# Dispatch to the experts on four row tiles of 32 tokens in fp32, into a group-major dispT

## The chip, the cores and the metric

One core of a Trainium2 chip runs the whole kernel. The metric is the device time of one execution in microseconds, the median over the runs. The core has a matrix engine (TensorE, PE in the rows, with its weight loads as PEld), VectorE (DVE), ScalarE (ACT), GpSimd (POOL), and a queue (SP) that here only issues DMAs. Each engine runs its own instruction stream; they meet at semaphores.

## What is computed

```python
h = einsum('bhid,oi,od->bho', x, weighted_sum, weight)     # x: 4 x 512 x 256 x 4
h = h + windowed_attention(layernorm(h))                   # 16 heads, 13 neighbours
x2 = layernorm(h)                                          # 4 x 512 x 256
grouped = x2.reshape(4, 16, 32, 256)                       # groups of t = 32 tokens
logits = einsum('bgtd,des->bgtes', grouped, controller) + tie   # 32 x 4 experts
perm = (logits == max(logits, axis=t))                     # one token per group and expert
dispatched = einsum('bgtd,bgtes->bgesd', grouped, perm)
inner = relu(einsum('bgesd,desf->bgesf', dispatched, f1) + bias)   # f = 32
intermediate = einsum('bgesf,esfd->bgesd', inner, f2)
h = h + einsum('bgesd,bgtes->bgtd', intermediate, perm)
```

There are 2048 tokens, in 16 tiles of 128 (four tiles a batch), 64 groups of 32 tokens (four a tile) and 128 experts. Everything is float32; products that need it are made of float32 operands split in a high and a low part (type fp32r in the rows).

## The kernel before

The four batches pass through the same stages: token product, first norm, projections, attention (scores, softmax, values, output projection), residual, second norm, transposes of the normalised rows `xn2`, routing. The batches are pipelined in a loop, so that late stages of a batch stand beside early ones of the next; behind the loop the end of batch 3 is written out straight. Each engine's order is written by hand. All results of TensorE go through eight PSUM banks, and a pair of semaphores per bank, `filled[k]` and `copied[k]`, with job numbers counted, orders the engines: `room(k, job)` (L342) makes TensorE wait until the bank's earlier results have been taken.

**Routing** of a batch: `turn_xn` (L389) transposes four tiles of `xn2` (8 transposes), ACT and DVE split them (`take_xn`, L691 and L887), `route` (L453) makes six matmuls with the controller, DVE adds the ties (`route_ties`, L943), takes the maximum over the 32 tokens (L950) and compares (`route_pick`, L952). The result `permT` has the experts on the partitions and tokens along them; it holds ones and zeros.

**Dispatch** comes behind the loop, for all 16 tiles t, and is spread over what is left of batch 3. For one tile:
- POOL casts the tile of `xn2` to fp32r, `x_cur_high` (`high_part`, L1203), and DVE subtracts it from `xn2` into `x_cur_low` (L1069);
- PE transposes the tile's 128 columns of `permT` into bank t%2 (`turn_perm`), and DVE multiplies it with `quarter` into `perm_bd` (L1074), which is 128 tokens x 512: four blocks of 128 experts, block c holding the rows of group c alone and zeros elsewhere;
- PE makes four matmuls of 128x512 (L554, L555): for each half of the 256 channels, the high and the low part as weights and `perm_bd` moving, into banks 4+2*(t%2) and the next, so that two tiles are in flight;
- ACT copies both banks (L801) into `dispT`, whose free axes are half, expert, group.

**Feed-forward**: four rounds of f1 (L586), each 64 matmuls of 64 columns on four column tiles of TensorE; the moving operand is `dispT[:, k, expert, :]`, 64 neighbouring numbers. The weights of rounds 0 and 1 (`f1_early`) are loaded before; those of f2 (`f2_sb`, L328) are loaded when the last value product is done, and those of rounds 2 and 3 (`f1_late`) when `permT` of the last batch is complete, all by the SP queue. ACT casts f2 in four pieces (`f2_highs`, L813), the first two over the place of `xn2`, so it first waits for the dispatch to be done with it; DVE makes the low parts 0 and 1 of f2 (L649) and POOL 2 and 3. DVE adds the bias to f1's results (L1109), ACT and DVE make the high and low parts of `inner` (L822, L1100), and PE runs the f2 products (L361) for eight steps u, transposes, and combines with `permT` (L622).

## Time and profile before

| | |
|---|---|
| median of 3 runs | 312.96 us (312.54 to 313.1) |
| span of the profiled execution | 312.5 us |
| PE busy | 261.3 us, 84% |
| DVE busy | 225.1 us, 72% |
| ACT busy | 148.8 us, 48% |
| POOL busy | 76.2 us, 24% |

The page gives for the profiled execution its span from the first to the last instruction and no other time; the span stands 0.46 us below the median of the runs. The dispatch runs from about 209 to 235 us of the span, f1 from 235.7 to 249.2 us, then come f2 and the combination. An engine's busy time is no measure of what it costs: the rows below show for a stretch who waited for whom. In "idle before <-releaser", the releaser is what the engine's wait ended on.

### The profile page before, as it was taken

Reading aid. Unit: us, or ns where it says so; the run is one execution under the profiler, and the core shown is the slowest. Engines: PE = TensorE matmul, PEld = TensorE weight load, DVE = VectorE, ACT = ScalarE, POOL = GpSimd, SP = SyncE. Lnnn points to the kernel's source line nnn. Section 1 sums busy time; section 2 is a strip of 40 time slices with the busy share of each in tenths; the row PEclk is TensorE's granted clock in tenths of the full one; section 3 lists DMA queues with packets and bytes.
Section 4 is the critical chain, followed back from the end, with each engine's and each line's share of the span. In section 5 each row is a group of like instructions: output and inputs, shape, how many; then the busy total and the mean of one; then the engine's idle time right before and its main releaser. Section 6 shows DMA issues by size and latency. Waiting matters only on the chain.

```text
span 312.5 us, 7844 instructions
## 1 busy us (share of the span) xinstructions
PE 261.3 (84%) x3049; PEld 221.6 (71%) x3049; DVE 225.1 (72%) x444; ACT 148.8 (48%) x256; POOL 76.2 (24%) x84
## 2 busy tenths in 40 slices
PE   4994039999999999999999996887996479887996
PEld 4894027999778898787997784655666469775663
DVE  5646960577856777847787568678986999996674
ACT  3433013245526345344444363416698647994332
POOL 0004930112431123511123413333242560000000
PEclk9999557999999999999999999699999978999999
DMA  7920171594004952034607049059991000000222
GB/s 225 228 55 4 67 268 30 135 208 182 2 15 120 144 192 67 0 67 123 78 0 234 34 112 154 6 109 193 190 291 33 4 0 2 2 0 19 84 86 84
DMA packets 42679, 30.06 MB, mean 96 GB/s; under 512 B 25216, under 2 KB 39584, under 8 KB 42656
## 3 DMA queue, kind: packets, MB, share of 16 engines
q1 hardware_dynamic: 42656, 29.74, 38.9%
q8 instruction: 16, 0.26, 0.3%
q14 instruction: 7, 0.06, 0.1%
HBM read 23.34 MB, written 4.33 MB: 89 GB/s over the span
## 4 chain that ended last, share of the span: by engine, by line
PE 69%; DVE 15%; issue 7%; ACT 7%; POOL 1%; DMA 1%; SPq 0%; ACTq 0%; DVEq 0%
PE bank L361 30%; PE bank L351 18%; PE bank L437 6%; PE bank L419 4%; DVE q_scale L993 3%; PE bank L450 3%; PE bank L622 3%; ACT inner_high L822 3%; PE bank L586 3%; DVE xn L876 2%; DVE interT L659 2%; ACT interT L659 2%; DVE xnT_low L851 1%; DVE perm_bd L1074 1%; PE bank L554 1%
## 5 line engine op out<-in xcount | busy, mean ns | idle before, releaser
L1165 POOL TENSOR_TENSOR score<-score,row_max 128x512 f32<-128x512 f32 x16 | 16.8, 1051 | 79.3 <-DVE row_max L905 79.3
L851 DVE TENSOR_TENSOR xT_low<-bank,xT_high 128x512 fp32r<-128x512 f32 x32 | 20.8, 687 | 12.2 <-ACT xT_high L679 12.1
L679 ACT CAST xT_high<-bank 128x512 fp32r<-128x512 f32 x32 | 17.7, 593 | 14.3 <-PE bank L351 14.3
L351 PE MATMUL bank<-ident,xn 128*128 128x128 f32 x64 | 9.8, 299 | 16.2 <-DVE xn L876 15.9
L1100 DVE SCALAR_TENSOR_TENSOR inner_low<-innerT,inner_high 32x256 fp32r<-32x256 f32 x32 | 21.9, 683 | 0.9
L801 ACT COPY dispT<-bank 128x512 f32 (+1 forms) x32 | 16.9, 590 | 9.7 <-PE bank L555 9.7
L351 PEld LDWEIGHTS bank<-ident,xn 128*128 128x128 f32 x64 | 7.5, 151 | 18.2 <-DVE xn L876 17.1
L679 ACT CAST xnT_high<-bank 128x512 fp32r<-128x512 f32 x16 | 8.8, 588 | 23.7 <-PE bank L351 23.5
L437 PE MATMUL bank<-v_bd,probT 128*32 128x128 f32 x512 | 18.6, 290 | 1.4 <-issue 1.4
L1156 POOL TENSOR_TENSOR rstd<-var_eps,minus_half 128x4 f32<-128x4 f32 x8 | 8.2, 1031 | 46.0 <-DVE var_eps L870 45.7
L351 PEld LDWEIGHTS bank<-ident,interT 128*128 128x128 f32 x128 | 13.7, 141 | 8.0 <-issue 8.0
L361 PE MATMUL bank<-inner_high,f_low 128*128 128x256 f32 x64 | 19.3, 302 | 0.0
L700 ACT COPY h<-bank 128x256 f32<-128x256 f32 x16 | 6.0, 373 | 27.9 <-DVE stat L861 27.9
L351 PE MATMUL bank<-ident,x_sb 128*128 128x128 f32 x128 | 18.5, 286 | 0.8 <-DVE xT_low L851 0.6
L361 PE MATMUL bank<-w_tok_high,xT_high 128*128 128x256 f32 x128 | 19.1, 292 | 0.0
L351 PE MATMUL bank<-ident,interT 128*128 128x128 f32 x128 | 17.2, 279 | 2.1 <-DVE interT L659 2.1
L659 ACT COPY interT<-bank 128x512 f32<-128x512 f32 x16 | 16.3, 1138 | 4.7 <-PE bank L361 4.5
L894 DVE TENSOR_TENSOR v_sb<-bank,v_bias 128x256 f32<-128x256 f32 x16 | 6.5, 422 | 16.2 <-PE bank L361 16.2
L361 PE MATMUL bank<-w_tok_low,xT_high 128*128 128x256 f32 x128 | 18.0, 283 | 0.0
L361 PE MATMUL bank<-w_tok_high,xT_low 128*128 128x256 f32 x128 | 18.0, 283 | 0.0
L450 PE MATMUL bank<-w_proj,attT 128*128 128x256 f32 x64 | 16.8, 385 | 1.0 <-DVE h L931 1.0
L437 PEld LDWEIGHTS bank<-v_bd,probT 128*32 128x32 f32 x512 | 14.1, 116 | 4.6 <-issue 4.1
(123 smaller groups left out, 723.7 us busy)
## 6 DMA issues: line engine op xcount, KB each, us to landing
x_sb<-x SPq DMA_DIRECT2D x16, 512.0 KB, 4.5
f_sb<-L_ffn_f SPq DMA_DIRECT2D x4, 1024.0 KB, 14.9
v_bd<-v_scratch SPq DMA_DIRECT2D x16, 240.0 KB, 4.0
k_bd<-kT SPq DMA_DIRECT2D x16, 128.0 KB, 2.4
v_scratch<-v_sb SPq DMA_DIRECT2D x4, 512.0 KB, 2.9
f_early<-L_ffn_f SPq DMA_DIRECT2D x4, 512.0 KB, 6.6
f_late<-L_ffn_f SPq DMA_DIRECT2D x4, 512.0 KB, 6.9
out<-y_sb SPq DMA_DIRECT2D x16, 128.0 KB, 1.7
```

Of the source, the lines that this page charges most:

```text
L351: last = nc.tensor.transpose(bank[i][0:m, n:n + k], s, ident[0:k, 0:k])
L361: last = nc.tensor.matmul(out, lhs, rhs, start=(n == 0), stop=(n == len(passes) - 1))
L419: last = nc.tensor.matmul(bank[4 + t][32 * c:32 * c + 32, n * P:(n + 1) * P], q_eo[:, half, blk, :, :].rearrange("p a q -> p (a q)"), k_bd ...
L437: last = nc.tensor.matmul(bank[4 + t][32 * c:32 * c + 32, n * P:(n + 1) * P], probT[:, t % 2, n, 32 * c:32 * c + 32], v_bd[:, blk, :, half ...
L450: last = nc.tensor.matmul(bank[3][:, 0:C], attT[:, t % 2, a, :], w_proj[:, a, :], start=(a == 0), stop=(a == 1))
L586: last = nc.tensor.matmul(bank[4 + s][32 * j:32 * j + 32, g * NG:(g + 1) * NG], (f1_early, f1_late)[rnd // 2][:, s, k, j, g * FF:(g + 1) * ...
L659: copy(dst, src).then_inc(copied[s], 1)
L679: nc.scalar.copy(dst, bank[i][:, :]).then_inc(high_done[i] if done is None else done, 1)
L801: nc.scalar.copy(dispT[:, half, :, groups], bank[k].rearrange("p (c e) -> p e c", c=4)).then_inc(copied[k], 1)
L851: nc.vector.tensor_tensor(dst, bank[i][:, :], high_part.bitcast(F32), ALU.subtract).then_inc(copied[i], 1)
L1100: nc.vector.scalar_tensor_tensor(out=inner_low[place_j], in0=innerT[rows, 4 * u:4 * u + 4, :], scalar=0.0, in1=inner_high[place_j].bitcast ...
L1165: nc.gpsimd.tensor_tensor(rows, rows, row_max[:, t, :].unsqueeze(2).broadcast_to([P, 16, KEYS]), ALU.subtract).then_inc(shifted, 1)
```

## The change

Three things change together.

1. **The matmuls.** One of them now covers one group instead of a tile: its weights are 32 tokens x 128 channels of `xn2` as it stands, in fp32 and unsplit, its moving operand the 32 rows of that group in `perm` (128 experts). With `tile_position=(32 * c, 0)` group c of a tile runs on rows 32c to 32c+31 of the array. A pair of tiles is one unit: 16 matmuls, row tile c always into bank 4+c (the eighth pair into banks 0 to 3), and all four banks must be free before a pair begins.
2. **The operands.** `x_cur_high`, `x_cur_low` and `perm_bd` are gone, with POOL's casts and DVE's L1069 and L1074 of before. In their place PE transposes `permT` a batch at a time (4 transposes) and DVE copies the bank once into `perm` (`take_perm`, L1069 of the new file, 128x512).
3. **The result.** `dispT` is now half, group, expert. A copy of a bank writes runs of 128 neighbouring numbers (L672, `take_dispatched`), and ACT takes three of a pair's four banks, DVE the fourth (of the last two pairs, two each). f1 reads `dispT[:, k, :, expert]`: 64 numbers that lie 128 numbers apart.

The waits follow: f1, ACT's `f2_highs` and POOL's memset of `inner_low` also wait for banks 0 to 3.

```diff
-        dispT = place("dispT", 2, EXPERTS, NG)
-        x_cur_from = at[0]
-        x_cur_high, x_cur_low = (place(f"x_cur_{n}", 4, C, dt=F32R) for n in ("high", "low"))
-        perm_bd = place("perm_bd", 2, 4, P, dt=F32R)
+        dispT = place("dispT", 2, NG, EXPERTS)
+        perm_from = at[0]
+        perm = place("perm", NT, EXPERTS)
...
+        PERM_BANK = (0, 1, 3, 1)
...
+        def pair_banks(i):
+            return [(4 + c, ENDW + i) for c in range(4)] if i < 7 else [(c, LAST_PAIR[c]) for c in range(4)]
...
             out_proj(0, L2, L3)
+            pe.wait_ge(perm_done, 1)
+            turn4(PERM_BANK[0], PERM_JOB[0], [permT[:, t * P:(t + 1) * P] for t in range(TILES)])
             values(3, 3, L01, LW)
...
-            def dispatch(t):
-                pe.wait_ge(copied[t % 2], perm_job(t) + 1)
-                pe.wait_ge(cur_ready, t + 1)
-                for half in range(2):
-                    k = 4 + 2 * (t % 2) + half
-                    room(k, ENDW + t // 2)
-                    cols = slice(half * P, (half + 1) * P)
-
-                    nc.tensor.matmul(bank[k][:, :], x_cur_high[:, t % 4, cols], perm_bd[:, t % 2, :, :], start=True, stop=False)
-                    nc.tensor.matmul(bank[k][:, :], x_cur_low[:, t % 4, cols], perm_bd[:, t % 2, :, :],
-                                     start=False, stop=True).then_inc(filled[k], 1)
...
+            def dispatch(i):
+                if i == 0:
+                    pe.wait_ge(xn2_kept, BATCH - 1)
+                if i % 2 == 0:
+                    pe.wait_ge(copied[PERM_BANK[i // 2]], PERM_JOB[i // 2] + 1)
+                for k, job in pair_banks(i):
+                    room(k, job)
+                for t in (2 * i, 2 * i + 1):
+                    for half in range(2):
+                        at_col = (t % 2) * C + half * P
+                        for c, (k, job) in enumerate(pair_banks(i)):
+                            rows = slice(32 * c, 32 * c + 32)
+                            last = nc.tensor.matmul(bank[k][:, at_col:at_col + P], xn2[rows, t, half * P:(half + 1) * P],
+                                                    perm[rows, t, :], start=True, stop=True, tile_position=(32 * c, 0))
+                            if t % 2 == 1 and half == 1:
+                                last.then_inc(filled[k], 1)
...
-                                                    dispT[:, k, 32 * j + 8 * rnd + g, :],
+                                                    dispT[:, k, :, 32 * j + 8 * rnd + g],
...
+        def take_dispatched(eng, copy, i, rows):
+            for c in rows:
+                k, job = pair_banks(i)[c]
+                eng.wait_ge(filled[k], job + 1)
+                copy(dispT[:, :, 8 * i + c:8 * i + 8:4, :].rearrange("p h s e -> p s h e"),
+                     bank[k].rearrange("p (s h e) -> p s h e", s=2, h=2)).then_inc(copied[k], 1)
...
-            with act.Fori(2, NT // 2) as i2:
-                for s in range(2):
-                    take_dispatched(s, i2, bass.ds(8 * i2 + 4 * s, 4))
+            for i in range(3, 6):
+                take_dispatched(act, nc.scalar.copy, i, (0, 1, 2))
+            for i in (6, 7):
+                take_dispatched(act, nc.scalar.copy, i, (0, 1))
...
+            def take_perm(b):
+                k = PERM_BANK[b]
+                dve.wait_ge(filled[k], PERM_JOB[b] + 1)
+                nc.vector.tensor_copy(flat(perm[:, 4 * b:4 * b + 4, :]), bank[k][:, :]).then_inc(copied[k], 1)
```

**Order on PE, around the output projections of batch 3.** `k_bd`, `v_bd` and `w_proj` belong to the attention, `ident` marks a transpose, `att` and `permT` are what is turned, `xn_53` is `xn2`. Before:

```order
L437 MATMUL bank<-v_bd,probT 32x128 x16
L351 MATMUL bank<-ident,att 128x128 x2
L450 MATMUL bank<-w_proj,attT 128x256 x2
L351 MATMUL bank<-ident,permT 128x128
L351 MATMUL bank<-ident,att 128x128 x2
L450 MATMUL bank<-w_proj,attT 128x256 x2
L351 MATMUL bank<-ident,permT 128x128
L450 MATMUL bank<-w_proj,attT 128x256 x2
L554 MATMUL bank<-perm_bd,x_cur_high 128x512
L555 MATMUL bank<-perm_bd,x_cur_low 128x512
```

The same stretch of the changed kernel:

```order
L352 MATMUL bank<-ident,permT 128x128 x4
L438 MATMUL bank<-v_bd,probT 32x128 x16
L352 MATMUL bank<-ident,att 128x128 x2
L451 MATMUL bank<-w_proj,attT 128x256 x2
L352 MATMUL bank<-ident,permT 128x128 x4
L352 MATMUL bank<-ident,att 128x128 x2
L451 MATMUL bank<-w_proj,attT 128x256 x2
L560 MATMUL bank<-perm,xn_53 128x128 x16
L451 MATMUL bank<-w_proj,attT 128x256 x2
L560 MATMUL bank<-perm,xn_53 128x128 x16
```

Four transposes of `permT` now stand ahead of the last value products and four ahead of the last transposes of `att`, and a pair's 16 dispatch matmuls stand ahead of the last output projection.

**Order on DVE, around the second norm of batch 3.** `stat`, `mean_var` and `var_eps` lead to the norm, which is the row that writes `xn_53`. Before:

```order
L933 BN_STATS stat_90<-h 128x6
L866 MEMSET var_eps_94 128x4
L868 BN_AGGR mean_var_92<-stat_90 128x2 x4
L870 TENSOR_TENSOR var_eps_94<-mean_var_92,var_eps_94 128x4
L1069 TENSOR_TENSOR x_cur_low<-xn_53,x_cur_high 128x256
L1074 TENSOR_TENSOR perm_bd<-bank,quarter 128x512
L876 TENSOR_SCALAR xn_53<-h,mean_var_92,rstd_96 128x256 x4
```

and after:

```order
L945 BN_STATS stat_90<-h 128x6
L672 COPY dispT<-bank 128x2x2x128
L878 MEMSET var_eps_94 128x4
L880 BN_AGGR mean_var_92<-stat_90 128x2 x4
L882 TENSOR_TENSOR var_eps_94<-mean_var_92,var_eps_94 128x4
L672 COPY dispT<-bank 128x2x2x128
L1069 COPY perm<-bank 128x512
L888 TENSOR_SCALAR xn_53<-h,mean_var_92,rstd_96 128x256 x4
```

A copy of the first pair now stands ahead of the variance, and a copy of the second pair and the copy of batch 2's choices stand ahead of the norm.

**Order on DVE, in the routing of batch 3.** Before, a tile's two operands stand between each two of its steps:

```order
L945 TENSOR_TENSOR logit<-bank,tie 128x512
L1069 TENSOR_TENSOR x_cur_low<-xn_53,x_cur_high 128x256
L1074 TENSOR_TENSOR perm_bd<-bank,quarter 128x512
L950 TENSOR_REDUCE gmax<-logit 128x16
L1069 TENSOR_TENSOR x_cur_low<-xn_53,x_cur_high 128x256
L1074 TENSOR_TENSOR perm_bd<-bank,quarter 128x512
L954 TENSOR_TENSOR permT<-logit,gmax 128x512
```

and after:

```order
L672 COPY dispT<-bank 128x2x2x128
L957 TENSOR_TENSOR logit<-bank,tie 128x512
L962 TENSOR_REDUCE gmax<-logit 128x16
L966 TENSOR_TENSOR permT<-logit,gmax 128x512
L672 COPY dispT<-bank 128x2x2x128
L1069 COPY perm<-bank 128x512
L672 COPY dispT<-bank 128x2x2x128 x5
```

The three steps of the routing follow one another, and behind them stand the copies of pairs 4 to 7.

## Rows read from the trace of the kernel before

**Rows 1.** The page: busy time by engine, and shares of the chain that ended last.

```profile
PE 261.3 (84%) x3049; PEld 221.6 (71%) x3049; DVE 225.1 (72%) x444; ACT 148.8 (48%) x256; POOL 76.2 (24%) x84
...
PE 69%; DVE 15%; issue 7%; ACT 7%; POOL 1%; DMA 1%; SPq 0%; ACTq 0%; DVEq 0%
```

**Rows 2.** Windows: length, busy PE, PEld, DVE, ACT, POOL, granted clock, DMA share, GB/s.

```profile
230.00:235.00 5.00, 4.59 (x21) 3.11 (x19) 3.28 (x7) 5.00 (x11) 2.42 (x3) 1.00 1.07 342
249.20:252.50 3.30, 3.30 (x23) 3.27 (x16) 3.27 (x2) 1.07 (x1) 3.30 (x2) 0.50 0.02 5
```

**Rows 3.** Groups by shape, 205 to 236 us: busy, mean ns, idle before and releaser.

```profile
L554 PE MATMUL bank<-perm_bd,x_cur_high 128*128 128x512 f32 x32 | 14.2, 443 | 1.3 <-DVE perm_bd L1074 1.3
L801 ACT COPY dispT<-bank 128x512 f32 x24 | 12.6, 590 | 3.7 <-PE bank L555 3.7
L555 PE MATMUL bank<-perm_bd,x_cur_low 128*128 128x512 f32 x32 | 12.6, 394 | 0.0
L1074 DVE TENSOR_TENSOR perm_bd<-bank,quarter 128x512 fp32r<-128x512 f32 x16 | 11.0, 685 | 0.8 <-PE bank L351 0.6
L1069 DVE TENSOR_TENSOR x_cur_low<-xn,x_cur_high 128x256 fp32r<-128x256 f32 x16 | 6.7, 418 | 0.0
```

**Rows 4.** Timeline, second norm and routing of batch 3: start, duration, engine, instruction.

```profile
212.98 1.12 POOL L1156 TENSOR_TENSOR rstd<-var_eps,minus_half 128x4 f32<-128x4 f32 x1 [4.48 <-DVE var_eps L870]
214.14 1.60 DVE L876 TENSOR_SCALAR xn<-h,mean_var,rstd 128x256 f32<-128x256 f32 x4 [0.30 <-POOL rstd L1156]
...
222.24 0.68 DVE L945 TENSOR_TENSOR logit<-bank,tie 128x512 f32<-128x512 f32 x1
223.81 0.67 DVE L950 TENSOR_REDUCE gmax<-logit 128x16 f32<-128x512 f32 x1
225.33 0.81 DVE L954 TENSOR_TENSOR permT<-logit,gmax 128x512 f32<-128x512 f32 x1
```

**Rows 5.** Timeline, end of the dispatch: ACT, then PE's last dispatch matmul.

```profile
227.99 7.33 ACT L801 COPY dispT<-bank 128x512 f32 x14 [0.59 <-PE bank L555]
235.21 3.72 ACT L813 CAST f_high_a<-f_sb 128x2048 fp32r<-128x2048 f32 x2
...
234.19 0.40 PE L555 MATMUL bank<-perm_bd,x_cur_low 128*128 128x512 f32 x1
```

**Rows 6.** Timeline, fp32 matmuls on column tiles, transposes, and the transposes' weight loads (PEld).

```profile
204.98 1.08 PE L437 MATMUL bank<-v_bd,probT 128*32 128x128 f32 x32
...
286.46 1.09 PE L351 MATMUL bank<-ident,interT 128*128 128x128 f32 x8
...
203.74 0.20 PEld L351 LDWEIGHTS bank<-ident,att 128*128 128x128 f32 x2 [0.28 <-POOL att L1172]
...
211.89 0.14 PEld L351 LDWEIGHTS bank<-ident,permT 128*128 128x128 f32 x1
```

**Rows 7.** Timeline behind the dispatch: PE's f1, POOL's and DVE's low parts.

```profile
235.68 3.22 PE L586 MATMUL bank<-dispT,f_early 128*32 128x64 f32 x216 [1.09 <-ACT dispT L801]
240.28 0.77 PE L586 MATMUL bank<-dispT,f_early 128*32 128x64 f32 x40 [1.38 <-issue]
244.28 1.99 PE L586 MATMUL bank<-dispT,f_late 128*32 128x64 f32 x127 [2.00 <-issue]
245.63 9.23 POOL L649 TENSOR_TENSOR f_low<-f_sb,f_high_b 128x2048 fp32r<-128x2048 f32 x2 [9.09 <-ACT f_high_b L813]
245.72 10.32 DVE L1100 SCALAR_TENSOR_TENSOR inner_low<-innerT,inner_high 32x256 fp32r<-32x256 f32 x4
256.10 0.58 PE L361 MATMUL bank<-inner_high,f_high_a 128*128 128x256 f32 x1 [2.25 <-DVE inner_low L1100]
```

**Rows 8.** DMA: instruction packets of the whole span, and of 232.9 to 233.1 us.

```profile
q8 instruction: 16, 0.26, 0.3%
q8 instruction: 1, 0.02, 35.0%
```

**Rows 9.** DMA issues of the page: f2's weights, KB each, us to landing.

```profile
f_sb<-L_ffn_f SPq DMA_DIRECT2D x4, 1024.0 KB, 14.9
```

118 lines of the change are left out of this document (46 added, 72 removed).

## The prediction

> **What bounds the kernel now.** I read the page's chain by engine first [rows 1]: PE holds 69% of it, and "issue" (an engine that waits for nothing the profile shows) 7%. But the share is a mean over the kernel. The change touches 209 to 249 us, so I went by windows, groups and timeline there. In the dispatch PE is busy 4.59 of 5 us at full clock, and so is ACT, 5.00 [rows 2]. The groups [rows 3] say what they do: PE 64 matmuls of 128x512, DVE a pair of operands for each of 16 tiles, ACT 32 copies (the rows show 24; eight more stand in a second form). At the end 14 of ACT's copies run without a gap in 7.33 us, one per 0.52 us, and PE's last matmul starts at 234.19 us [rows 5]. So the tail of the dispatch is a triple tie: per tile ACT needs 1.05 us, PE for four matmuls and a transpose 1.04 us, and DVE for its two operands about the same.
>
> How much of that tail can go depends on when it may start: it is fed by batch 3's routing, a chain through DVE and POOL. Its rows are [rows 4]: power 212.98, norm 214.14, then transposes and six controller matmuls, ties 222.24, maximum 223.81, pick 225.33 to 226.14 us. The last three start 1.57 and 1.52 us apart though they last 0.68, 0.67 and 0.81 us: DVE makes a tile's operands between each two, 0.9 us of other work.
>
> Then who waits for the end of the dispatch? ACT's casts of f2 start at 235.21, in the same moment as its last copy ends, PE's f1 at 235.68 [rows 5, 7]. The casts release the rest: POOL's two low parts, 9.23 us, start at 245.63 and keep DVE's low parts of inner at 10.32 us for four; only when these are done does PE go on with the second f2 step, 256.10 us [rows 7]. That is 20.9 us after the casts' start, a distance made of ACT's, DVE's and POOL's work that the change leaves alone. So the span follows the casts' start one for one, as long as f1 keeps up.
>
> **The matmuls.** Removed: 64 of 128x512. They run at 0.232 us each (the four of a tile start 0.24, 0.23, 0.23 apart), 14.9 us, plus 16 single transposes. Added: 8 pairs of 16 fp32 matmuls of 128 moving columns. The trace has no row tile. It has column tiles in fp32: 32 records of 128 columns in 1.08 us, of which 0.27 is the last one's way through [rows 6], so four per 0.109 us. An fp32 matmul leaves two records; the same ratio gives 8 x 0.109 = 0.87 us a pair. With about 0.35 us for two changes of tiling and the first one's way through I take 1.2 us a pair, 9.8 us for eight instead of 14.9. Below that, nothing; above, see rival A. The four transposes of a batch come to 0.82 us + way through, from eight records in 1.09 us [rows 6].
>
> **DVE.** Removed: 16 x (0.685 + 0.418) = 17.7 us [rows 3]. Added: four perm copies and ten bank copies of 128x512, at what another PSUM operation of that size takes, 0.69 us (L1074), of which 0.60 counts in a row: 14 x 0.6 = 8.4 us. **POOL** loses 16 casts, which were off the path. **ACT** has 22 copies in place of 32, 0.59 us alone and 0.52 in a row [rows 3, 5].
>
> **The new limit of a pair.** All four banks must be free before a pair starts, so PE and ACT alternate instead of overlapping: PE 1.2 us, then ACT three copies 1.64 us, and two hand-overs of about 0.1 us: 3.0 us a pair, against 2.1 us for two tiles before. Eight pairs so would last 24 us; what saves the change is that pairs 0 to 4 lie where PE waits for DVE and POOL anyway, and that pair 7 has its own banks. I put the order together from the trace's times.
>
> *Ahead of the norm.* Four transposes go ahead of the last value products: +0.5 us on everything behind. Pair 0 goes ahead of the last output projection: +1.2 us less the wait that PE has there for `att`. On DVE a copy of pair 0 ahead of the variance, of pair 1 and perm's of batch 2 ahead of the norm take the place of three tiles' operands. Last residual done 212.65, variance 213.8, power 215.0, but pair 1 ends only at 214.5, its copy at 215.2, perm 215.8; norm 215.8 to 217.4 us. That is 1.7 us later than now.
>
> *Routing.* Pair 2 is done at 217.5, the transposes at 218.6. On ACT pair 2's three copies stand ahead of the casts of these: 219.2, casts to 220.3, low parts to 221.0; pair 3 on PE meanwhile; controller matmuls 221.1 to 222.7, now 218.82 to 220.45: 2.2 us late. Ties start 222.75. Here the operands between are gone: steps of 0.6, 0.6 and 0.81 us and two short waits of 0.1 give the pick's end at 225.0, **1.1 us earlier** than 226.14.
>
> *Tail.* Pair 4 (PE 222.4 to 223.6) is copied at 225.3. The transposes of batch 3's choices run from 225.1, and the copy to `perm` is done at 226.35. Pair 5 still belongs to batch 2: 225.75 to 226.95, copied at 228.65. Pair 6 then runs to 229.95, pair 7 to 231.0 in its own banks; ACT's last copy ends at 232.15 us, DVE's at 232.5. Against 235.21 the casts begin **3.1 us earlier**; f1, which waits for both engines, at 232.6 instead of 235.68.
>
> **Behind the dispatch.** f1 reads 64 numbers 512 bytes apart instead of neighbours. It leaves 512 records as before. What limits f1 today is not the read: 216 records last 3.22 us, so all 512 are some 7 us of work, yet f1 takes 13.5 us, since PE stands 1.38 and 2.00 us with "issue" as the cause, and 2.3 us once more [rows 7]. I take these for instruction supply: q8 brings the code in packets, 16 in the whole span, 0.26 MB, one of them at 233 us, just ahead of f1 [rows 8]. The weights of f2 (14.9 us to landing) and f1 compete with them, 342 GB/s at 230 to 235 us [rows 9, 2]. I let the gaps stay as they are. The third round of f1 ends 40 records into the row at 244.28, just ahead of DVE's low parts at 245.72, which POOL's 9.23 us beside them stretch; so a later f1 is partly covered, and I give it 1 us of room. Edits with no price: POOL's memset and added waits on banks 0 to 3 end with the same copies; `f1_late` starts with the pick, 1.1 us earlier, and is late for nothing.
>
> The clock: PE ran at full clock through the dispatch (1.00) and at the lower level, 0.50, from 249.2 to 252.5 us after f1's stands [rows 2]. PE is less busy in the new dispatch; a drop there costs each pair up to 0.9 us (rival C).
>
> Sum: 312.5 - 3.1 = 309.4 us span; the median stands 0.46 above the span: **309.9 us**. Its own range: copies at 0.52 or 0.59 (22 copies, the last 13 on the path: up to +0.9), 0.35 us of overhead per pair at 0.2 or 0.5 (three pairs on the path: -0.5, +0.5): 308.8 to 311.0.
>
> **Rival A, slower: the weight loads come one after another.** Each row tile needs all 128 weight columns, where the column tiles of today load 32. Two 128-column loads stand 0.06 us apart at the least (a lone one 0.14, two 0.20) [rows 6]. If the four tiles' loads do not overlap each other, a pair needs 32 x 0.06 = 1.92 us in place of 0.87, +1.05, and seven pairs are on the path (the eighth partly): +7 us, span 316.5, **317 us**. It decides the sign from 0.44 us more a pair. At 0.109, the pace of loads and matmuls in a run of transposes [rows 6], it would be 328. For it: no row shows two loads at once. Against: matmuls of different tiles do run at once. Chance 0.17. The Trainium skill speaks on both sides: "TensorE: Matmul & The Clock Gate", section on LDWEIGHTS, has the load go by columns and not rows, so that 32x128 costs as much as 128x128, P/1.2, by its figure 107 ns; by that rule the sum would be the 328. "TensorEngine Tiling (Array Packing)", Key Properties, says that different tiles can load and multiply in parallel; by that the sum stands at 309.9. No row here tells.
>
> **Rival B: the strided read costs.** The stride is new, and no row has it. If f1's moving read at 512-byte steps takes twice as long, the 512 records are 14 us of work instead of 7. They already have 13.5 us, as long as the code comes no faster, so most of it fills today's gaps: +1 to 1.5 us, **311.3 us**. At four times it would be 28 us of work, +14.5 us, 324 us; from about 2.2 times on the sign turns. Against: ACT's copies today write `dispT` in steps of 256 bytes at 0.59 us for 512 numbers [rows 3], but a write by ACT is a far relative. Chance 0.13, most of it at the small end. The Trainium skill, "SBUF — State Buffer", on its cachelines, says that accesses that cross to a new 16-byte line pay a penalty, which speaks against the change: each number now lies in a line of its own. The trace has nothing to hold against it.
>
> **Rival C: late code, or a lower clock in the dispatch.** The new dispatch has PE wait for ACT between pairs; a clock of 0.50 in it, or a code packet that comes 2 us late while f2's weights load, costs 1 to 3 us: **312 us**. For it: 0.50 at 249.2 us after PE's stands [rows 2]. Against: the new dispatch has 256 records of loads and matmuls each where PE waits for others half of the time, so that code has time to come. Chance 0.15.
>
> **Rival D: the change does not pay.** The dispatch is only moved in front of the routing and the time comes out within 0.2% of before, which is about what a measurement of this kernel can tell: 312.96 us. It needs 3 us of unseen waits. Chance 0.05. That more is gained, 308.3, because the norm is not held by pair 1, I give 0.06.
>
> **Numbers.** Forecast 0.44, A 0.17, B 0.13, C 0.15, D 0.05, more gained 0.06. The range leaves out A and some tails: 308.2 to 314. Faster by over 0.2%: forecast, more gained, most of B, two thirds of C: 0.72; same 0.08; slower 0.20.
>
> **What the profile will show.** Right: a pair's 16 matmuls in 0.9 to 1.3 us; ACT's last dispatch copy ends near 232.1 and the casts start there; the second f2 step 20.9 us behind. The norm starts near 215.8, the pick ends near 225.0. Wrong by A: PEld rows of `perm` one after another and a pair of over 1.9 us. Wrong by B: f1's rows longer than 3.2 us for 216. Wrong by C: a clock of 0.50 between 209 and 232 us or "issue" ahead of a pair. What would overturn it all is a pair cycle much over 3.0 us.

## The result, and the profile after

| | before | changed |
|---|---|---|
| median of 10 runs | 313.04 us (311.48 to 315.51) | 315.99 us (312.96 to 317.43) |
| ratio, 95% interval | 1 | 1.0069 (1.0036 to 1.0102) |
| span of the profiled execution | 312.5 us | 314.7 us (its time 316.57 us) |

The change made the kernel slower by 0.7%, and the prediction of 309.9 us, faster, was wrong. The ratios in this document leave out executions that took over 1.5% more than the fastest of the same kernel. The page of the changed kernel, as [rows 1] for the one before:

```profile
PE 264.1 (84%) x3241; PEld 227.9 (72%) x3241; DVE 216.4 (69%) x426; ACT 144.3 (46%) x246; POOL 70.3 (22%) x68
...
q8 instruction: 18, 0.29, 0.4%
...
PE 69%; DVE 19%; issue 5%; ACT 4%; DMA 1%; POOL 1%; SPq 0%; DVEq 0%; ACTq 0%
```

DVE, ACT and POOL each lost work, 8.7, 4.5 and 5.9 us, and the chain still got longer; the share of it that lies on DVE rose from 15 to 19%. Idle engines are not time saved. The groups of the dispatch, by shape, 205 to 250 us, as [rows 3]:

```profile
L672 ACT COPY dispT<-bank 128x512 f32<-128x512 f32 x22 | 11.4, 595 | 13.6 <-PE bank L560 13.6
L560 PE MATMUL bank<-perm,xn 32*128 32x128 f32 x256 | 10.6, 311 | 4.9 <-ACT dispT L672 3.3 <-DVE dispT L672 1.7
L593 PE MATMUL bank<-dispT,f_early 128*32 128x64 f32 x256 | 9.8, 334 | 3.7 <-DVE dispT L672 2.0 <-issue 1.7
L672 DVE COPY dispT<-bank 128x512 f32<-128x512 f32 x10 | 6.6, 685 | 5.5 <-PE bank L560 5.5
L1069 DVE COPY perm<-bank 128x512 f32<-128x512 f32 x4 | 2.7, 682 | 0.3 <-PE bank L352 0.3
```

The copies cost what was forecast. The third row does not: f1's matmuls last 334 ns each. The timeline of PE (start, duration, instruction; in brackets how long PE stood before it and what ended that) shows pair 1, pair 2, then pairs 6 and 7, and f1:

```profile
212.45 1.17 PE L560 MATMUL bank<-perm,xn 32*128 32x128 f32 x32 [1.66 <-DVE dispT L672]
...
215.43 2.09 PE L560 MATMUL bank<-perm,xn 32*128 32x128 f32 x32 [0.86 <-ACT dispT L672]
...
228.87 2.07 PE L560 MATMUL bank<-perm,xn 32*128 32x128 f32 x64 [1.81 <-ACT dispT L672]
232.96 1.05 PE L593 MATMUL bank<-dispT,f_early 128*32 128x64 f32 x23 [2.02 <-DVE dispT L672]
235.70 8.73 PE L593 MATMUL bank<-dispT,f_early 128*32 128x64 f32 x233 [1.69 <-issue]
244.17 9.59 PE L593 MATMUL bank<-dispT,f_late 128*32 128x64 f32 x256
...
258.14 0.39 PE L362 MATMUL bank<-inner_high,f_high_a 128*128 128x256 f32 x1 [1.34 <-DVE inner_low L1105]
```

A pair takes 1.17 us, and 2.09 in the stretch of lower clock; pairs 6 and 7 together take 2.07. Behind its first 23 records f1 stands 1.69 us with "issue" as the cause. f1's second half takes 9.59 us for 256 records, where [rows 7] have 216 in 3.22. The other engines, as [rows 4, 5, 7]:

```profile
215.22 1.37 DVE L888 TENSOR_SCALAR xn<-h,mean_var,rstd 128x256 f32<-128x256 f32 x4
...
222.69 0.69 DVE L957 TENSOR_TENSOR logit<-bank,tie 128x512 f32<-128x512 f32 x1 [0.78 <-PE bank L362]
223.42 0.69 DVE L962 TENSOR_REDUCE gmax<-logit 128x16 f32<-128x512 f32 x1
224.14 0.69 DVE L966 TENSOR_TENSOR permT<-logit,gmax 128x512 f32<-128x512 f32 x1
...
249.76 8.32 DVE L1105 SCALAR_TENSOR_TENSOR inner_low<-innerT,inner_high 32x256 fp32r<-32x256 f32 x4
...
230.03 2.05 ACT L672 COPY dispT<-bank 128x512 f32<-128x512 f32 x4 [1.42 <-PE bank L560]
231.94 3.77 ACT L822 CAST f_high_a<-f_sb 128x2048 fp32r<-128x2048 f32 x2
```

And the windows (length, PE, PEld, DVE, ACT, POOL, clock, DMA share, GB/s), as [rows 2]:

```profile
215.00:220.00 5.00, 4.57 (x52) 4.04 (x56) 2.69 (x7) 2.67 (x6) 0.00 (x0) 0.50 1.13 203
230.00:235.00 5.00, 1.99 (x58) 1.49 (x52) 3.52 (x5) 4.97 (x6) 1.81 (x1) 0.92 0.92 291
250.00:255.00 5.00, 5.00 (x115) 4.74 (x107) 5.00 (x1) 0.29 (x1) 5.00 (x2) 1.00 0.01 3
```

The difference is best read in four stretches of the profiled executions, between events that every version has: the first output projection of batch 3 (L450 before, L451 after), the start of ACT's casts of f2, PE's second f2 step, the end of the span. The table is worked out from those starts in the timelines, for the kernels below too.

| us | to the projection | to the casts | to the second f2 step | to the end | span |
|---|---|---|---|---|---|
| before | 204.02 | 31.19 | 20.89 | 56.40 | 312.5 |
| changed | 203.03 | 28.91 | 26.20 | 56.56 | 314.7 |
| before_strided | 204.39 | 31.19 | 23.60 | 58.02 | 317.2 |
| f1_near | 204.14 | 29.74 | 20.51 | 58.81 | 313.2 |
| quads | 202.37 | 27.65 | 24.13 | 56.35 | 310.5 |
| quads_swap | 203.73 | 28.14 | 22.73 | 58.10 | 312.7 |
| quads_swap_fill | 202.23 | 28.06 | 22.45 | 58.16 | 310.9 |
| after_shift | 202.95 | 30.79 | 24.36 | 56.70 | 314.8 |
| quads_shift | 203.07 | 30.99 | 21.60 | 56.24 | 311.9 |
| quads_late | 202.70 | 29.04 | 24.11 | 58.95 | 314.8 |
| before_shift | 204.05 | 31.19 | 20.45 | 57.91 | 313.6 |

The first stretch differs by up to 2 us between kernels whose code there is nearly alike, and the last by 2.7: one profile's span says less than its middle stretches. In these the changed kernel wins 2.28 us up to the casts and loses 5.31 behind them.

The last stretch has a cause that the windows from 280 to 291 us show (before, then before_strided; the granted clock stands ahead of the last two numbers):

```profile
280.00:291.00 11.00, 8.88 (x88) 6.58 (x86) 7.68 (x12) 5.71 (x8) 0.00 (x0) 1.00 0.08 25
280.00:291.00 11.00, 8.48 (x60) 7.54 (x59) 7.58 (x12) 5.77 (x7) 0.00 (x0) 0.84 0.01 1
```

The five executions of the table with a mean clock of 1.00 there have a last stretch of 56.2 to 56.7 us, the six with 0.84 have 57.9 to 59.0. A fall of the clock late in the kernel thus goes with some 1.9 us on the mean, and I count it neither for nor against a kernel.

### The profile page after: what moved, and what is told of

Read it like the earlier page. It is cut to its first block, busy times and chain, and to the rows that moved or that the text cites. A ratio compares the mean times of both kernels' runs of the same rounds, so it can differ in the third digit from the quotient of the medians.

```text
span 314.7 us, 8131 instructions
## 1 busy us (share of the span) xinstructions
PE 264.1 (84%) x3241; PEld 227.9 (72%) x3241; DVE 216.4 (69%) x426; ACT 144.3 (46%) x246; POOL 70.3 (22%) x68
## 3 DMA queue, kind: packets, MB, share of 16 engines
q1 hardware_dynamic: 42656, 29.74, 38.9%
## 4 chain that ended last, share of the span: by engine, by line
PE 69%; DVE 19%; issue 5%; ACT 4%; DMA 1%; POOL 1%; SPq 0%; DVEq 0%; ACTq 0%
PE bank L362 27%; PE bank L352 18%; PE bank L438 5%; DVE inner_low L1105 5%; PE bank L593 5%; PE bank L420 4%; DVE interT L666 4%; PE bank L451 4%; DVE q_scale L1005 3%; PE bank L560 3%; PE bank L629 3%; ACT dispT L672 2%; DVE xn L888 2%; DVE xnT_low L863 1%; DVE dispT L672 1%
## 5 line engine op out<-in xcount | busy, mean ns | idle before, releaser
L352 PE MATMUL bank<-ident,xn 128*128 128x128 f32 x64 | 10.5, 317 | 15.2 <-DVE xn L888 15.2
L1105 DVE SCALAR_TENSOR_TENSOR inner_low<-innerT,inner_high 32x256 fp32r<-32x256 f32 x32 | 19.9, 623 | 0.9
L352 PEld LDWEIGHTS bank<-ident,xn 128*128 128x128 f32 x64 | 8.3, 161 | 16.8 <-DVE xn L888 16.0
L362 PE MATMUL bank<-inner_high,f_low 128*128 128x256 f32 x64 | 18.0, 282 | 0.0
L672 ACT COPY dispT<-bank 128x512 f32<-128x512 f32 x22 | 11.4, 595 | 13.6 <-PE bank L560 13.6
L689 ACT COPY mixed<-bank 128x512 f32<-128x512 f32 x16 | 9.4, 585 | 16.5 <-PE bank L352 16.5
```

What stands on the lines that cost most here:

```text
L352: last = nc.tensor.transpose(bank[i][0:m, n:n + k], s, ident[0:k, 0:k])
L362: last = nc.tensor.matmul(out, lhs, rhs, start=(n == 0), stop=(n == len(passes) - 1))
L672: copy(dispT[:, :, 8 * i + c:8 * i + 8:4, :].rearrange("p h s e -> p s h e"), bank[k].rearrange("p (s h e) -> p s h e", s=2, h=2)).then_in ...
L1105: nc.vector.scalar_tensor_tensor(out=inner_low[place_j], in0=innerT[rows, 4 * u:4 * u + 4, :], scalar=0.0, in1=inner_high[place_j].bitcast ...
```

## The experiments

My theory after the result: f1's strided read is the loss. The rival: f1 is slow for its code, its waits or the clock.

**f1_near**, the read alone, in the changed kernel. It reads other numbers than its expert's, so its results are wrong; so are those of f1_steps.

```diff
-                                                    dispT[:, k, :, 32 * j + 8 * rnd + g],
+                                                    dispT[:, k, (32 * j + 8 * rnd + g) // 2, g % 2 * NG:g % 2 * NG + NG],
```

> The changed kernel with one edit: f1 reads 64 neighbouring numbers of dispT, at other places than its expert's, so its products are of the wrong numbers. Theory (the 512-byte step of f1's moving operand is what costs): four f1 records per 0.056 us as in the kernel before, not 0.144; f1 ends near 246.5 us of the span, not 253.7, the second f2 step starts 20.9 us behind the casts of f2, near 252.8, and the kernel takes 309 to 310.5 us. Rival (f1 is slow because of the waits, the code or the clock at its start, and the step is innocent): four records stay at 0.144 us and the time at 316.

Measured 313.37 us (310.12 to 316.11), ratio to before 1.0001 (0.9967 to 1.0036). Behind the casts the stretch falls from 26.20 to 20.51 us. That is the read, but not the read alone, because the stand behind 23 records is gone too; PE's rows of f1:

```profile
234.66 2.32 PE L593 MATMUL bank<-dispT,f_early 128*32 128x64 f32 x151 [1.75 <-DVE dispT L672]
238.39 1.70 PE L593 MATMUL bank<-dispT,f_early 128*32 128x64 f32 x105 [1.41 <-issue]
```

The code lies as in the changed kernel, so a new piece still begins behind 23 records. But its packet (see quads below) starts at 232.07 us and not at 233.16, and f1 starts later, at 234.66 and not 232.96: here the packet was in time. By ratios and medians the changed kernel lost 2.1 to 2.6 us to the read and what hangs on it.

The time is 3 us over what I expected. Two stretches of lower clock stand in the profiled execution: the last one (58.81 us in the table), and one at 229 to 232 us, in which pairs 6 and 7 took 3.45 us in place of 2.07:

```profile
229.46 3.45 PE L560 MATMUL bank<-perm,xn 32*128 32x128 f32 x64 [1.83 <-ACT dispT L672]
```

**before_strided**, the layout alone, in the kernel before.

```diff
-        dispT = place("dispT", 2, EXPERTS, NG)
+        dispT = place("dispT", 2, NG, EXPERTS)
...
-                                                    dispT[:, k, 32 * j + 8 * rnd + g, :],
+                                                    dispT[:, k, :, 32 * j + 8 * rnd + g],
...
-                    nc.scalar.copy(dispT[:, half, :, groups], bank[k].rearrange("p (c e) -> p e c", c=4)).then_inc(copied[k], 1)
+                    nc.scalar.copy(dispT[:, half, groups, :], bank[k].rearrange("p (c e) -> p c e", c=4)).then_inc(copied[k], 1)
```

> The kernel before with one edit: dispT is group-major, ACT's copies write runs of 128 neighbouring numbers, and f1 reads with a step of 512 bytes. Theory: four f1 records per 0.144 us, f1's 512 records 18.5 us with no stand for code between them in place of 13.5, second f2 step 3 to 5 us later than 256.1, the kernel 3 to 5 us slower than before (ratio 1.010 to 1.016). Rival (the step costs only beside the new dispatch): ratio 1.000 to 1.003. ACT's copies: 0.59 us as before if the step of their writes did not matter, less if it did.

Measured 316.82 us, ratio 1.0105 (1.0059 to 1.0151), 3.3 us and as expected. The stretch behind the casts grows by 2.71 us: the price of the read alone, after it has filled the stands that f1 had before. ACT's copies stay at 590 ns: the runs of 16 bytes of the kernel before cost no more than these of 512. f1 shows no stand:

```profile
236.05 9.58 PE L586 MATMUL bank<-dispT,f_early 128*32 128x64 f32 x256 [1.11 <-ACT dispT L801]
245.38 9.62 PE L586 MATMUL bank<-dispT,f_late 128*32 128x64 f32 x256
```

**f1_steps**, which step costs. Round 0 of f1 reads in steps of 2 numbers, the others in steps of 4, 16 and 128.

> The changed kernel with f1 reading in steps of 8 bytes in round 0, 16 in round 1, 64 in round 2 and 512 in round 3 (all four at other places than its expert's, so the products are of the wrong numbers). If the price is that each number lies in another 16-byte piece, four records take 0.144 us in rounds 1 to 3, and less, between 0.056 and 0.144, in round 0. If the price comes from the long distance (512 bytes), rounds 0 to 2 run at 0.056 us and round 3 alone at 0.144.

The spacing of four records, from the starts of single records in the trace:

```
step of the read     clock 1.00    clock 0.50
4 bytes (before)        56 ns        107 ns (quads)
8 bytes (round 0)       60 ns        107 ns
16 bytes (round 1)     117 ns        118 ns
64 bytes (round 2)     119 ns
512 bytes (round 3)    146 ns        142 to 148 ns (changed kernel)
```

Each expectation was half right. An 8-byte step is nearly free, from 16 bytes on the read takes twice as long at full clock, and the long distance adds another quarter. At 16 and at 512 bytes the spacing does not depend on the clock, at 4 and 8 bytes it does; I read this as the read being the limit in the one case and the array in the other. At clock 0.50 a step of 16 bytes therefore costs only a tenth. The Trainium skill, "SBUF — State Buffer", on cachelines, has lines of 16 bytes of which two hits are needed for full bandwidth; 60 ns at two hits a line and 117 at one agree with it. The added price of 512 bytes is not in that sentence.

**expert_major**: the changed kernel with the old layout, so that f1 reads near and the copies scatter single numbers.

```diff
-                copy(dispT[:, :, 8 * i + c:8 * i + 8:4, :].rearrange("p h s e -> p s h e"),
+                copy(dispT[:, :, :, 8 * i + c:8 * i + 8:4].rearrange("p h e s -> p s h e"),
```

> The changed kernel with dispT left expert-major as in the kernel before: f1 reads 64 neighbouring numbers, and the bank copies of ACT and DVE write single numbers 256 bytes apart. Theory (the dispatch on row tiles gains 3.3 us, the read alone takes it back): 309 to 310.5 us, ratio to before 0.988 to 0.992, if the copies keep 0.59 and 0.69 us. Rival (the scattered writes cost what the scattered reads did): copies of 1.2 us or more, each pair 1.8 us longer, the time back at 313 or over.

Measured 324.61 us, ratio 1.0357 (1.0309 to 1.0406): the rival. The groups:

```profile
L672 ACT COPY dispT<-bank 128x512 f32<-128x512 f32 x22 | 22.1, 1166 | 14.5 <-PE bank L560 14.5
...
L672 DVE COPY dispT<-bank 128x512 f32<-128x512 f32 x10 | 11.6, 1208 | 10.5 <-PE bank L560 10.5
```

Single numbers 256 bytes apart double the copies, from 595 to 1166 and from 685 to 1208 ns. The layout can't just be turned back: with this order of the groups either the read or the writes pay.

**quads**: a unit is one half of the channels for the four tiles of a batch, and the groups of a batch lie in the order row tile, tile.

```diff
+                half = i % 2
+                for s in range(4):
+                    t = i // 2 * 4 + s
+                    for c, (k, job) in enumerate(pair_banks(i)):
...
+                at_group = i // 2 * 16 + 4 * c
+                copy(dispT[:, i % 2, :, at_group:at_group + 4], bank[k].rearrange("p (s e) -> p e s", s=4)).then_inc(copied[k], 1)
```

> The row tiles kept, the read put right without scattered single writes: a unit of the dispatch is now one half of the channels for the four tiles of a batch (still 16 matmuls, row tile c into bank 4+c), so that a bank holds four tiles of the same row tile; with the groups of a batch kept in the order row tile, tile, a copy writes runs of 16 bytes as in the kernel before, and f1 reads 64 neighbouring numbers. Theory: copies of 0.59 us (ACT), not the 0.98 of expert_major, f1 at four records per 0.056 us, the time that of f1_near: 310 to 314 us, median 313, ratio 0.995 to 1.002. Rival (the 16-byte runs are not what makes the copies of the kernel before quick): copies near 0.98 us, 322 us or more.

Measured 313.18 us (309.36 to 315.79), ratio 0.9972 (0.9934 to 1.0011). Copies:

```profile
L673 ACT COPY dispT<-bank 128x512 f32<-128x512 f32 x22 | 11.4, 595 | 12.4 <-PE bank L560 12.4
```

Here nobody pays for the layout, and up to the casts the kernel is 3.54 us ahead of before, more than I forecast. Yet it is not shown to be faster than before. What is lost stands behind the casts, 24.13 us, in a stand and in a clock of 0.50 from 233.5 to 240.3 us (128 records in 3.64 us, at full clock 1.99):

```profile
231.03 0.54 PE L593 MATMUL bank<-dispT,f_early 128*32 128x64 f32 x23 [2.02 <-DVE dispT L673]
234.32 3.64 PE L593 MATMUL bank<-dispT,f_early 128*32 128x64 f32 x128 [2.75 <-issue]
238.30 2.62 PE L593 MATMUL bank<-dispT,f_early 128*32 128x64 f32 x105 [0.34 <-issue]
```

PE stands 2.75 us after 23 records. The code comes by DMA in packets of 16 KB (q8: 16 of them, 0.26 MB, in the kernel before); call what one brings a piece. The packet that belongs to this place starts at 231.86 us, while the weight loads still run (about 350 GB/s up to 233 us), and PE goes on at 234.32. In the changed kernel the packet starts at 233.16 and PE goes on at 235.70 us.

**row_runs**: the four matmuls of a row tile in a row (the loop over c outside).

> The changed kernel with the 16 matmuls of a pair in another order: the four of row tile 0, then the four of row tile 1, and so on. Theory (four row tiles load and multiply at once when neighbours in the order are of different tiles, which gives 32 records in 1.17 us): now each matmul follows one of its own tile, a record takes 0.109 us, and a pair 3.5 us or more, about 2.3 us longer, 330 us in all. Rival (the concurrency doesn't hang on the order): 1.17 us a pair and 316 us.

339.04 us in one run. PE's rows of pairs 0, at full clock, and 3, at the lower:

```profile
209.03 2.82 PE L560 MATMUL bank<-perm,xn 32*128 32x128 f32 x32
...
227.61 5.13 PE L560 MATMUL bank<-perm,xn 32*128 32x128 f32 x32
```

2.82 against 1.17 us: the row tiles do work at once when neighbours in the order are of different tiles, and hardly when they are not. My figure of 3.5 was too high at full clock. Eight pairs at 2.82 in place of 1.17 would make 13 us; by this estimate about half of the 23 us is the lower clock, which this kernel had from 214 to 262 us.

**quads_swap and quads_swap_fill**, for PE's stands at the end and the clock.

```diff
-            return [(4 + c, ENDW + i) for c in range(4)] if i < 7 else [(c, LAST_PAIR[c]) for c in range(4)]
+            return [(c, LAST_PAIR[c]) for c in range(4)] if i == 6 else [(4 + c, ENDW + min(i, 6)) for c in range(4)]
...
+                for c in range(n):
+                    nc.tensor.transpose(bank[k][0:P, c % 4 * P:c % 4 * P + P], permT[:, c % 4 * P:c % 4 * P + P], ident[0:P, 0:P])
```

> quads with one more edit: unit 6 goes into banks 0 to 3 and unit 7 into 4 to 7. Theory (at the end PE and ACT take turns because all four banks must be free, PE standing 1.8 us ahead of unit 6): PE makes unit 6 right behind unit 5, ACT copies seven banks in a row without a stand, and the casts of f2 start 1.0 to 1.5 us earlier than in quads; time 1 to 1.5 us under quads. Rival (the clock falls or the code comes late and gives the gain back): no difference to quads beyond 0.5 us.

> quads_swap with 24 transposes added whose results nobody reads, in three places where PE waits (6 behind unit 4, 8 behind unit 5, 10 behind unit 7). Theory (what takes the gain of f1_near back is the clock, which falls to its lower level in the dispatch or in f1 after PE's waits): granted clock 1.00 from 225 to 245 us in most runs, mean clock of the runs 0.95 or more, time 1 to 2 us under quads_swap. Rival (the clock goes its own way, or the late code packets are what costs): time equal to quads_swap or up to 0.5 us more for the added matmuls.

Measured 313.43 and 312.92 us, ratios 0.9979 (0.9941 to 1.0017) and 1.0000 (0.9968 to 1.0031). Neither did what I expected. With the filled waits the clock was 1.00 from 220 to 250 us in the profile, and it bought nothing that can be measured; but both profiled executions had the lower clock in their last stretch (58.1 and 58.16 us), so the trial of the clock is not clean. Their 24 transposes had moved the code, and f1 stood at its very start and every 128 records:

```profile
232.02 1.99 PE L601 MATMUL bank<-dispT,f_early 128*32 128x64 f32 x127 [1.52 <-issue]
235.72 2.11 PE L601 MATMUL bank<-dispT,f_early 128*32 128x64 f32 x128 [1.71 <-issue]
```

128 records are 256 instructions (each has a weight load and a matmul), one packet of 16 KB. So the stands sit at the borders of the pieces, and these can be moved.

**after_shift, before_shift, quads_shift, quads_swap_shift**: an alignment of PE's code (the slot is 75, in before_shift 22 and ahead of tile 2), to put these places elsewhere.

```diff
+            pe.addr_align(256, offset=75, max_nops=0)
             dispatch(1)
```

 Theory (the 1.69 us in which PE stands after the first 23 records of f1 is a wait for a code packet, and its place follows from the code's position alone): no stand in f1's first 88 records, first round of f1 done 1.5 us earlier, time 314 to 315, 1 to 2 us under the changed kernel's 316.0. Rival (the stand has another cause, such as f1's weights or the clock): it stays behind 23 records and the time at 316.

> The kernel before with the counter-edit: PE's code is aligned ahead of tile 2 of the dispatch so that a new piece of code begins 209 instructions ahead of f1 and 47 behind its start, as in the changed kernel. Theory: f1 stands for its code after 23 records and not after 216, its first round ends 1 to 2 us later than the 239.4 of before, and the time is 0.5 to 1.5 us over before (ratio 1.002 to 1.005). Rival: no stand there, ratio 1.000.

> quads (row tiles, contiguous f1 read) with the code aligned ahead of unit 1 as in after_shift. Theory (what held quads at the time of before, though its casts of f2 began earlier, was the stand of 2.75 us for code after 23 records of f1): first round of f1 done 2 to 2.5 us earlier, the second f2 step 20.9 us behind the casts and not 24, time 311 or less, ratio to before 0.990 to 0.994. Rival (the clock takes it back): 313.

> quads_swap (unit 6 in banks 0 to 3, unit 7 in 4 to 7) with the same alignment. Theory: as quads_shift, and 0.5 to 1 us better, since the casts start earlier relative to unit 5: 310 to 311 us. Rival: equal to quads_shift, because the casts then wait for the same ACT copies.

Measured 316.35, 314.66, 313.78 and 314.22 us, ratios 1.0087 (1.0057 to 1.0116), 1.0024 (0.9985 to 1.0063), 1.0011 (0.9977 to 1.0044) and 1.0006 (0.9973 to 1.0040). The theory said where, and the stand went there; it did not say that it would vanish, and I had expected that. In after_shift the stand behind 23 records is gone, and there is a new one inside the last two pairs (1.74 us; at the same border 0.64 us in quads_shift and 3.36 us in quads_swap_shift):

```profile
230.48 2.33 PE L560 MATMUL bank<-perm,xn 32*128 32x128 f32 x36 [1.74 <-issue]
234.68 9.57 PE L594 MATMUL bank<-dispT,f_early 128*32 128x64 f32 x254 [1.87 <-DVE dispT L673]
```

The table has it: 1.88 us longer up to the casts, 1.84 shorter behind them. before_shift shows a stand behind 151 records and none behind 23:

```profile
235.71 2.32 PE L587 MATMUL bank<-dispT,f_early 128*32 128x64 f32 x151 [1.09 <-ACT dispT L802]
239.41 1.67 PE L587 MATMUL bank<-dispT,f_early 128*32 128x64 f32 x105 [1.38 <-issue]
```

151 is 23 and 128, so the border was moved to where I wanted it, behind 23, and PE did not stand there, against the theory (the ratio fits both it and the rival). The packet of this piece had started at 218.41 us, long before. The alignment had put the border before it just ahead of tile 2, which starts at 213.92 us. In the changed kernel that border lies, counted in the code, ahead of pair 5, which starts at 225.89 us. The place of a border in f1 alone thus costs nothing (20.45 us behind the casts, 20.89 in before): it costs where PE comes to it before the packet has.

**before_wide, after_wide, quads_wide, quads_swap_fill_wide**: is the packet late because of the loads? f2's weights in 32 loads over all partitions.

```diff
-            for j in range(4):
-                sp.dma_start(f2_sb[32 * j:32 * j + 32, :, :],
-                             f2_d.rearrange("(j g f) d -> j f g d", j=4, g=32)[j]).then_inc(f2_loaded, 16)
+            for q in range(32):
+                sp.dma_start(f2_sb[:, q, :],
+                             f2_d.rearrange("(j g f) d -> j f g d", j=4, g=32)[:, :, q, :]).then_inc(f2_loaded, 16)
```

> The kernel before with f2's weights loaded by 32 DMAs of 128 partitions (128 KB each) instead of 4 of 32 partitions (1 MB each), the control of the three others. Theory (the 4 large loads keep the DMA engines full at 190 GB/s for 22 us, and code packets queue behind them): DMA share clearly under 1 from 208 to 225 us, each new piece of PE's code is there 3.8 us after the last one is entered; the kernel before has its stands where they cost little, so 312 to 313.5 us, ratio 0.995 to 1.001.

> The changed kernel with the same 32 loads. Theory (the stand after 23 records of f1 is a late code packet): it goes or falls under 0.5 us, the first round of f1 ends 1 to 2 us earlier, and the time falls by 1 to 2 us to 314 to 315; the strided read stays at 0.144 us per four records. Rival (f1's stand is not a matter of the DMA queues): 1.7 us as before and 316 us.

> quads (row tiles, contiguous read) with the same 32 loads. Theory: the stand of 2.75 us after 23 records goes to under 1, the second f2 step comes 20.9 to 22 us behind the casts, 311 us, ratio to before 0.990 to 0.996. Rival (the clock takes what the code gives): 313.

> quads_swap_fill (unit 6 in banks 0 to 3, 24 transposes in PE's waits) with the same 32 loads. Theory (dispatch gain of 3 us, minus clock, minus code, each removed here): 310 to 311 us, ratio 0.988 to 0.994. Rival (the 24 transposes only shift the code and delay it): equal to quads_wide or worse.

All four took 336 to 337 us: SP needs 1.34 us for each issue, 32 of them last some 42 us, and ACT waits for the last. As a version this is useless, but it answers the question in part. With the DMA engines at a share of 0.28 and not full, after_wide's f1 has no stand in its first half, and quads_wide has none behind 23 records, where quads had 2.75 us, and one of 0.76 us behind 151:

```profile
230.84 9.57 PE L593 MATMUL bank<-dispT,f_early 128*32 128x64 f32 x256 [2.02 <-DVE dispT L672]
```
```profile
238.01 3.09 PE L593 MATMUL bank<-dispT,f_early 128*32 128x64 f32 x105 [0.76 <-issue]
```

The later stands of f1 stay: before_wide stands 1.07 us behind 216 records (1.38 in before), and quads_swap_fill_wide, whose stand of 1.52 us at the start of f1 is gone, stands behind the next 127 still:

```profile
233.41 2.11 PE L601 MATMUL bank<-dispT,f_early 128*32 128x64 f32 x128 [1.38 <-issue]
```

The loads do not explain these; I put them down to the steady pace of the packets (last section).

**quads_late and quads_late_fill**: f1's late weights only behind unit 6; then 46 transposes in PE's waits.

```diff
+            sp.wait_ge(filled[7], FFN0)
             load_f1(f1_late, (2, 3))
```

> quads with f1's late weights (2 MB) loaded only when unit 6 of the dispatch is done (about 228 us, f2's 4 MB have then landed) and not at the routing's end (223 us). Theory (the code packet for f1's first piece comes only when the flood of loads ends: at 231.86 us in quads, in the moment in which 347 GB/s fall to 61): the packet comes near 228 to 229 us, the stand of 2.75 us behind 23 records goes or falls under 1 us, f1's first round is done 2 us earlier relative to the casts, time 311 to 312. Rival (the stand only moves to the next piece, or the clock takes it): 313.

> quads_late with 46 transposes added whose results nobody reads, in six of PE's waits (12 and 8 ahead of units 1 and 2, 6 and 10 behind units 4 and 5, 10 behind unit 7), and the code aligned so that new pieces begin 209 instructions ahead of f1 and 47 behind its start, as in quads. Theory (a part of the loss is the clock, which falls when PE has stood): granted clock 1.00 from 210 to 250 us and mean clock of the runs at 0.945 or more as in the kernel before, against 0.929 in quads; time 1 us or more under quads_late. Rival (the clock costs nothing on the path, since ACT, DVE and POOL set it): equal to quads_late or slower by the added matmuls' time.

Measured 316.55 us, ratio 1.0055 (1.0012 to 1.0098), and 321.65 us, ratio 1.0250 (1.0195 to 1.0305). In quads_late the stand behind 23 records is gone, and f1 stands 4.07 us one piece later, now that the loads run beside it:

```profile
232.75 3.21 PE L594 MATMUL bank<-dispT,f_early 128*32 128x64 f32 x151 [2.02 <-DVE dispT L674]
240.03 3.09 PE L594 MATMUL bank<-dispT,f_early 128*32 128x64 f32 x105 [4.07 <-issue]
```

Its packet starts at 237.70 us, as the loads end. In quads_late_fill the alignment put a new piece into unit 2, under f2's loads, and PE stood 6.76 us there (and 5.13 us behind 151 records of f1, under f1's loads):

```profile
222.09 1.65 PE L561 MATMUL bank<-perm,xn 32*128 32x128 f32 x19 [6.76 <-issue]
```

So where PE's code enters a new piece while the weights come in, it may stand up to 6.8 us, but need not: it stood 0.16 us behind 23 records in f1_steps and not at all in f1_near and before_shift, where PE came later or the packet earlier. In the three stands for which both times are given here, PE goes on 2.3 to 2.5 us after the packet's start. That packets start late while the loads keep the DMA engines full is shown by the moved borders, the moved loads and the thin loads together; by what rule they queue is not. A version clearly faster than both kernels I did not find; quads comes nearest.

## Why the prediction failed, point by point

**The matmuls: right.** A pair takes 1.17 us, forecast 1.2. Rival A (serial weight loads) is out. Of the two pages of the Trainium skill weighed there, the one that lets tiles load and multiply in parallel ("TensorEngine Tiling (Array Packing)", Key Properties) describes what was measured, 1.17 us a pair, as long as the order alternates; row_runs, 2.82 us, shows the other case.

**The order and the copies: right.** Norm 215.22 us (forecast 215.8), pick's end 224.83 (225.0), end of ACT's last copy 232.08 (232.15), casts 231.94 (232.1), copies at 0.595 and 0.685 us. Part of the agreement is luck: this execution was 1.0 us ahead at the first projection, and fell back in a stretch of clock 0.50. Counted from the projection the gain was 2.28 us, and 3.54 in quads, which had full clock up to the casts, against my 3.1.

**Behind the dispatch: the step that failed.** I wrote that the span follows the casts' start one for one, with 20.9 us behind it that the change leaves alone "as long as f1 keeps up", and priced f1's new read at nothing in the sum. f1 did not keep up, and the stretch was 26.20 us. The 5.31 us come from three terms.

- The stride, 2.71 us (before_strided). I had it as rival B at 2 times the read, with the small end likelier; it was 2.6 times. By my own sum that would be 18.2 us of work against 13.5, so 4.7 less the 1 us of room, more than the 2.71 measured; and with that room the sign turns at about 2.5 times, not at 2.2. I also took ACT's writes of before for single numbers 256 bytes apart, as a sign against B; they are runs of four numbers, and single ones cost double (expert_major).
- The code, 1.69 us. I let the stands "stay as they are", though the change rewrites some 500 instructions ahead of f1 and so moves every border of a piece. The stand that fell behind 216 records before, where it was hidden, fell behind 23, ahead of the first round that DVE waits for. after_shift moved 1.84 us out of this stretch and as much into the one before it.
- f1's start, 1.02 us behind the casts and not 0.47. DVE's last copy ended at 232.60 us, 0.66 behind the start of the casts, and f1 began 0.36 later. That copy's end was forecast well (232.5); the hand-over of 0.36 us, as long in the kernel before, I had at 0.1.

This leaves some 0.4 us open.

**The clock, rival C: seen; it moves the time, but not the sign.** 0.50 from 215 to 220 us in the profile, a pair at 2.09 us. The runs show what it goes with. In the changed kernel the one with the highest mean clock, 0.962, took 312.96 us, and the five at 0.938 to 0.941 took 316.1 to 317.4. In the kernel before, over all sessions, the runs at 0.956 took 311.3 to 312.3 us and those at 0.940 from 312.7 to 316.1. At 0.956 to 0.962 the changed kernel (313.0 to 314.1) is thus still the slower one, by about 2 us: the clock is not what turned the sign. In quads the run at 0.961 took 309.36 us and those at 0.923 to 0.929 from 312.8 to 313.8, apart from one at 0.924 with 315.39. Most runs of quads had 0.93 where before had 0.945, and this may be what hides its gain in the dispatch; that is not shown, since quads_swap_fill held the clock up from 220 to 250 us and gained nothing clear, with its code moved.

**The sum's base: two errors that cancel.** I put 0.46 us between span and time; the runs that list both show 1.7 to 1.9. The profiled execution of before, 312.5 us, was thus one of the slower of its kernel, whose typical span is 311.2 us. With both put right the same gain of 3.1 us gives 309.9 again, so the base is not where the prediction failed. The range given for the sum alone does not follow from its own steps: 0.5 below and 1.4 above 309.9 are 309.4 to 311.3.

## What to carry to other kernels

Price a new layout on both sides, at the reader as at the writer: in f1 (64 columns on four column tiles, full clock) the moving read of fp32 was nearly free at a step of 8 bytes and cost double from 16 on, and a copy's writes of single numbers cost double too, while runs of 16 bytes cost nothing; a reordering of what shares a bank (quads) may give both sides what they need. In long straight code look where the 256-instruction borders fall and what loads run there, since any edit moves them, and a stand that was hidden can come to the front. And compare stretches between common events, not spans: in the changed kernel the stretches told apart 2.3 us won and 5.3 us lost where the span showed 2.2.

## What I had not expected of the hardware

- The read's price does not depend on the clock from 16 bytes on: four records 117 ns at clock 1.00 and 118 at 0.50; at 8 bytes 60 and 107.
- f1 with a contiguous read is limited by its code: 128 records take 1.8 us, but the next packet starts about 3.8 us behind the last (238.09, 241.90, 245.70 us in before). I estimate from this that a read of half the speed, 3.7 us for 128 records, would have been nearly free; 2.6 times cost 2.7 us.
- SP took 1.34 us for each of the 32 issues of f2's thin loads, against 0.63 us for f1's late ones in the changed kernel. But behind the 32 f1's own took 1.5 us, so the form of the load alone does not explain it.
- Wait instructions of PE whose semaphores are already there, up to two in one, start 0.11 us apart. Five stand ahead of f1 in the changed kernel, but only three of them behind the last one that had to wait, as many as in the kernel before.
- A stretch of clock 0.50 between 281 and 291 us, in six of the eleven executions of the table, went with 1.9 us on the last stretch.
